# Differential attention tiles mixed by a ratio, with the row scale put on the weighed outputs

**Profile.** One profiled execution on the slowest core, in us unless ns is written; L12 is line 12 of the kernel. 1 busy time (PEld: TensorE's weight loads), 2 busy tenths in 40 slices (PEclk: granted clock), 3 DMA queues, 4 the chain that ended last, 5 costly groups with the idle time before them and its releaser, 6 DMA issues.

```text
span 331.5 us, 5764 instructions; the slowest of 8 cores (319.2 to 331.5 us)
## 1 busy us (share of the span) xinstructions
PE 319.5 (96%) x1916; PEld 223.9 (68%) x1916; DVE 254.6 (77%) x496; ACT 260.7 (79%) x577; POOL 222.3 (67%) x207
## 2 busy tenths in 40 slices
PE   7999999999899999999999999999999999999994
PEld 7788788887566665556556556556557788888883
DVE  4876988885889998888989888786776666666663
ACT  3878888886789997999999999997772477777761
POOL 2545677994699897899888889878941535555510
PEclk9999999999988888888888888888889999999999
DMA  5686655330700000000000000000000003333001
GB/s 160 175 218 162 159 161 160 95 95 3 182 10 2 0 2 1 2 0 2 0 4 0 2 0 4 0 2 0 2 0 4 0 2 95 95 95 97 1 0 33
DMA packets 21535, 16.77 MB, mean 51 GB/s; under 512 B 3289, under 2 KB 17410, under 8 KB 21506
## 3 DMA queue, kind: packets, MB, share of 16 engines
q1 hardware_dynamic: 21506, 16.41, 18.4%
HBM read 16.14 MB, written 0.26 MB: 49 GB/s over the span
## 4 chain that ended last, share of the span: by engine, by line
PE 82%; DVE 11%; ACT 3%; POOL 2%; issue 1%; DVEq 0%; POOLq 0%; ACTq 0%
PE psA L1015 15%; PE psO L1049 10%; PE psA L35 9%; PE psA L36 8%; PE psA L39 8%; PE psT L35 5%; PE psT L39 5%; PE psT L36 5%; PE psM L35 4%; DVE neg_max L634 4%; PE psT L1037 4%; PE psM L39 2%; PE psM L36 2%; PE psT L892 2%; DVE e L641 1%; ACT e L826 1%
## 5 line engine op out<-in xcount | busy, mean ns | idle before, releaser
L634 DVE TENSOR_REDUCE neg_max<-psA 128x1 f32<-128x512 f32 x128 | 82.0, 682 | 16.4 <-PE psA L1015 15.9
L826 ACT ACTIVATE e<-psA,neg_max 128x512 f32<-128x512 f32 x128 | 87.1, 695 | 2.8 <-DVE neg_max L634 2.5
L566 DVE TENSOR_TENSOR e<-psA,e 128x512 f32<-128x512 f32 (+1 forms) x68 | 44.9, 660 | 34.7 <-PE psA L39 29.0
L474 POOL TENSOR_TENSOR e<-e 128x512 f32<-128x512 f32 x48 | 62.5, 1303 | 5.6
L763 ACT ACTIVATE e<-psA 128x512 f32<-128x512 f32 (+1 forms) x68 | 38.9, 572 | 24.3 <-PE psA L39 22.0
L468 POOL TENSOR_SCALAR e<-e,recips 128x512 f32<-128x512 f32 x48 | 44.2, 921 | 16.3 <-DVE recips L638 16.1
L446 POOL TENSOR_TENSOR wd_lo<-raw_d,wd_hi 128x512 fp32r<-128x512 f32 x15 | 20.3, 1354 | 31.1 <-ACT wd_hi L747 30.3
L833 ACT ACTIVATE room<-psT 128x512 f32<-128x512 f32 x60 | 36.6, 610 | 5.6 <-PE psT L1037 5.3
L1015 PEld LDWEIGHTS psA<-k_hi,q_hi 64*128 64x128 f32 x128 | 13.2, 204 | 40.1 <-ACT e L826 22.1
L1049 PE MATMUL psO<-room,v_sb 128*64 128x512 f32 x112 | 35.2, 721 | 0.8
L1015 PE MATMUL psA<-k_hi,q_hi 64*128 64x512 f32 x128 | 35.2, 546 | 0.3 <-ACT e L826 0.2
(11 more groups left out here) (192 smaller groups left out, 740.3 us busy)
## 6 DMA issues: line engine op xcount, KB each, us to landing
raw_g<-in_L_ffn_Wg_dram SPq DMA_DIRECT2D x16, 256.0 KB, 3.1
raw_u<-in_L_ffn_Wu_dram SPq DMA_DIRECT2D x16, 256.0 KB, 3.8
raw_d<-in_L_ffn_Wd_dram SPq DMA_DIRECT2D x16, 256.0 KB, 4.7
room<-in_L_attn_Wq_dram SPq DMA_DIRECT2D x4, 256.0 KB, 6.6
room<-in_L_attn_Wk_dram SPq DMA_DIRECT2D x4, 256.0 KB, 7.1
room<-in_L_attn_Wv_dram SPq DMA_DIRECT2D x2, 256.0 KB, 5.6
room<-in_L_attn_Wo_dram SPq DMA_DIRECT2D x2, 256.0 KB, 5.5
x_a<-in_L_attn_X_dram SPq DMA_DIRECT2D x2, 128.0 KB, 2.7
```

The lines of the kernel that those rows point to most:

```text
L474: nc.gpsimd.tensor_tensor(e1[:, i % E1], e1[:, i % E1], e2[:, i % E2], ALU.add).then_inc(probs_pool, 1)
L566: nc.vector.tensor_tensor(hid[:, g % 2, at], psU[g % 2][:, at], gate[:, g % 2, at], ALU.mult).then_inc(hid_done, 1)
L634: nc.vector.tensor_reduce(neg_max[:, i % E1, n:n + 1], psA[i % 2][:, n], axis=AX_X, op=ALU.max, negate=True).then_inc(max_done, 1)
L826: nc.scalar.activation(e, psA[i % 2][:, n], ACT.Exp, bias=neg_max[:, i % E1, n:n + 1], accum_out=sums[:, i % E1, n:n + 1]).then_inc(exp_do ...
```

**Starting point.**

| what | value |
| --- | --- |
| time, median of 2 | 333.98 us (333.86 to 334.1) |
| profiled execution, its time and the span of its slowest core | 333.32 us, 331.5 us |
| spans of the 8 cores | cores 0 to 3 and 6 to 7: 319.2 to 320.5 us; cores 4 and 5: 331.5 and 331.0 us |
| mean granted TensorE clock | 0.996 to 1.000, and 0.908 and 0.907 on cores 4 and 5 |
| busy, share of the span: PE, PEld, DVE, ACT, POOL | 96%, 68%, 77%, 79%, 67% |

**Computes.**

```
x = x + 0.5 * ffn(layernorm(x))
x = x + attention(layernorm(x))          # differential attention, 16 heads of 64
x = x + 0.5 * ffn(layernorm(x))

# attention, for each head
A1 = Q1 @ K1.T / 8;  A2 = Q2 @ K2.T / 8
P = softmax(A1) - lam * softmax(A2)
O = P @ V
Y = concat(O) @ Wo + bo                  # then a layernorm and * 0.2
```

**Modification.** The first 56 of the 64 tiles (all pairs of heads but the last) are now mixed as E1 + c E2 with c = -lam s1/s2. GpSimd computes c, one value for a query, for each of them; on six tiles of eight it scales E2 by c and adds it, and on two (3 and 7 of eight) VectorE does both in one operation. VectorE scales no E2 there. The factor 1/s1 is put on the weighed outputs, where the queries lie along the row: SyncE stores the reciprocals of a head into a row in DRAM, and loads them again as a row that is spread over 64 partitions. VectorE multiplies psO by it into an SBUF tile, from which the high and the low half are then taken; the next pair may be weighed after that multiplication. The order of the loads is cut so that these transfers come between two uses of the ring of weights. The last eight tiles are mixed as before. The core of the diff, in this order: settings, SyncE, GpSimd, VectorE, ScalarE, TensorE.

```diff
+    RATIO = 2 * QT * LAST
     SCALED_V, SCALED_LESS, MIXED_V = (0, 2), (2,), (3,)
+    RATIO_MIXED_V, RATIO_COPIED_V = (3, 7), ()
     def scaled_by_vector(i):
-        return i == SLOTS - 1 or i % QT in SCALED_V and i % (2 * QT) not in SCALED_LESS
+        return not by_ratio(i) and (i == SLOTS - 1 or i % QT in SCALED_V and i % (2 * QT) not in SCALED_LESS)
...
-    O_HIGH, O_LOW = (20, 15), (21, 16)
+    O_SCALE, O_HIGH, O_LOW = (20, 15), (20, 15), (21, 16)
...
+        def scale_out(h):
+            sp.wait_ge(recip_done, (h + 1) * QT)
+                sp.dma_start(scale_rows[h].rearrange("(t q) -> q t", q=P), recips[:, h * QT:(h + 1) * QT, 0]).then_inc(rows_out, DMA)
+        def scale_in(h):
+            g, n = divmod(h, 2)
+            sp.wait_ge(rows_out, (h + 1) * DMA)
+            if g >= 2:
+                sp.wait_ge(o_scale_done, g - 1)
+            sp.dma_start(row_scale[n * D:(n + 1) * D, g % 2], scale_rows[h:h + 1].to_broadcast([D, S])).then_inc(rows_in, DMA)
+        for h in range(2 * LAST):
+            scale_out(h)
+            scale_in(h)
...
+        def mix_by_ratio(i):
+            pool.wait_ge(recip_done, i + 1)
+            nc.gpsimd.tensor_scalar(ratios[:, i:i + 1], sums[:, i, 0:1], recips[:, i, 1:2], minus_lam[:], ALU.mult, ALU.mult).then_inc(ratio_done, 1)
+            if not mixed_by_vector(i):
+                pool.wait_ge(ratio_done, i + 1)
+                nc.gpsimd.tensor_scalar(e2[:, i % E2], e2[:, i % E2], ratios[:, i:i + 1], 1.0, ALU.mult, ALU.mult).then_inc(e2_pool, 1)
+                pool.wait_ge(*e2_scaled(i))
+                nc.gpsimd.tensor_tensor(e1[:, i % E1], e1[:, i % E1], e2[:, i % E2], ALU.add).then_inc(probs_pool, 1)
...
+        def mix_by_ratio(i):
+            dve.wait_ge(ratio_done, i + 1)
+            nc.vector.scalar_tensor_tensor(e1[:, i % E1], e2[:, i % E2], ratios[:, i:i + 1], e1[:, i % E1],
+                                           ALU.mult, ALU.add).then_inc(probs_dve, 1)
+        def scale_o(g):
+            dve.wait_ge(pv_done, g + 1)
+            dve.wait_ge(rows_in, 2 * (g + 1) * DMA)
+            nc.vector.tensor_tensor(o_scaled[:, g % 2], psO[:], row_scale[:, g % 2], ALU.mult).then_inc(o_scale_done, 1)
         def low_o(g):
             dve.wait_ge(o_hi_done, g + 1)
-            nc.vector.scalar_tensor_tensor(o_lo[g], psO[:], bv_s[:, g:g + 1], f32(o_hi[g]), ALU.add, ALU.subtract).then_inc(o_lo_done, 1)
+            nc.vector.scalar_tensor_tensor(o_lo[g], o_scaled[:, g % 2], bv_s[:, g:g + 1], f32(o_hi[g]), ALU.add, ALU.subtract).then_inc(o_lo_done, 1)
...
                     reciprocals(past)
+                if (g := pair_due(i, O_SCALE)) is not None:
+                    scale_o(g)
...
         def high_o(g):
-            act.wait_ge(pv_done, g + 1)
-            nc.scalar.activation(o_hi[g], psO[:], ACT.Identity, bias=bv_s[:, g:g + 1]).then_inc(o_hi_done, 1)
+            act.wait_ge(o_scale_done, g + 1)
+            nc.scalar.activation(o_hi[g], o_scaled[:, g % 2], ACT.Identity, bias=bv_s[:, g:g + 1]).then_inc(o_hi_done, 1)
...
             if kt == 0:
-                wait(pe, o_lo_done, g)
+                wait(pe, o_scale_done, g)
```

More of the change, by code:

```diff
@@ L116, in program @@
     v_sb = m.sb("v_sb", [P, J, H, D])
-    neg_max, sums, recips = m.sb("neg_max", [P, E1, 2]), m.sb("sums", [P, E1, 2]), m.sb("recips", [P, E1, 2])
+    neg_max, sums = m.sb("neg_max", [P, E1, 2]), m.sb("sums", [P, SLOTS, 2])
+    recips, ratios = m.sb("recips", [P, SLOTS, 2]), m.sb("ratios", [P, SLOTS])
+    row_scale, o_scaled = m.sb("row_scale", [P, 2, S]), m.sb("o_scaled", [P, 2, S])
+    scale_rows = nc.dram_tensor("scale_rows", [H, S], F32).ap()
     e1, e2 = m.sb("e1", [P, E1, S]), m.sb("e2", [P, E2, S])
@@ L163, in program @@
         m.sem(n) for n in ("e1_scaled", "e2_dve", "e2_pool", "probs_dve", "probs_pool"))
+    ratio_done, rows_out, rows_in, o_scale_done = (m.sem(n) for n in ("ratio_done", "rows_out", "rows_in", "o_scale_done"))
     probs_T, copied_act, copied_dve = m.sem("probs_T"), m.sem("copied_act"), m.sem("copied_dve")
@@ L341, in kept, with by_ratio, mixed_by_vector, scaled_by_pool @@
         return probs_kq[:, h % HB, :, qt * P:(qt + 1) * P].rearrange("p k (n q) -> p k n q", q=D)
+    RATIO = 2 * QT * LAST
     SCALED_V, SCALED_LESS, MIXED_V = (0, 2), (2,), (3,)
+    RATIO_MIXED_V, RATIO_COPIED_V = (3, 7), ()
     COPIED_V = (SLOTS - 3,)
+    def by_ratio(i):
+        return i < RATIO
+    def mixed_by_vector(i):
+        return i % (2 * QT) in RATIO_MIXED_V if by_ratio(i) else i % QT in MIXED_V
     def scaled_by_vector(i):
-        return i == SLOTS - 1 or i % QT in SCALED_V and i % (2 * QT) not in SCALED_LESS
+        return not by_ratio(i) and (i == SLOTS - 1 or i % QT in SCALED_V and i % (2 * QT) not in SCALED_LESS)
+    def scaled_by_pool(i):
+        return not (mixed_by_vector(i) if by_ratio(i) else scaled_by_vector(i))
     def copied_by_vector(i):
-        return i in COPIED_V
-    def mixed_by_vector(i):
-        return i % QT in MIXED_V
+        return 2 * QT <= i < RATIO and i % (2 * QT) in RATIO_COPIED_V or i in COPIED_V
     def count(which, i):
-        return sum(s % QT in which for s in range(i + 1))
+        return sum(which(s) for s in range(i + 1))
     def pool_mixed(i):
-        return i + 1 - count(MIXED_V, i)
+        return i + 1 - count(mixed_by_vector, i)
     def e2_scaled(i):
-        by_vector = sum(scaled_by_vector(s) for s in range(i + 1))
-        return (e2_dve, by_vector) if scaled_by_vector(i) else (e2_pool, i + 1 - by_vector)
+        return (e2_dve, count(scaled_by_vector, i)) if scaled_by_vector(i) else (e2_pool, count(scaled_by_pool, i))
     def mixed(i):
-        return (probs_dve, count(MIXED_V, i)) if mixed_by_vector(i) else (probs_pool, pool_mixed(i))
+        return (probs_dve, count(mixed_by_vector, i)) if mixed_by_vector(i) else (probs_pool, pool_mixed(i))
     block = ctx.enter_context(nc.Block())
@@ L414, in load_x @@
             sp.dma_start(x_a[:, tiles[half]], X_v[:, tiles[half]]).then_inc(x_in[half], DMA)
+        def scale_out(h):
+            sp.wait_ge(recip_done, (h + 1) * QT)
+            with nc.allow_non_contiguous_dma("one value of a partition to each place of a row"):
+                sp.dma_start(scale_rows[h].rearrange("(t q) -> q t", q=P), recips[:, h * QT:(h + 1) * QT, 0]).then_inc(rows_out, DMA)
[5 more added lines that the diff above has]
+            sp.dma_start(row_scale[n * D:(n + 1) * D, g % 2], scale_rows[h:h + 1].to_broadcast([D, S])).then_inc(rows_in, DMA)
         load_x(0)
@@ L427, in _ @@
                 load_biases()
-        for u in range(NE + RING, PASSES * NE):
+        for u in range(NE + RING, NE + 2 * RING):
+            load_use(u)
+        for h in range(2 * LAST):
+            scale_out(h)
+            scale_in(h)
+        for u in range(NE + 2 * RING, PASSES * NE):
             load_use(u)
@@ L461, in feed_forward @@
                     split_attention(A_PIECES.index(A_STEP[c - 1]), A_STEP[c - 1])
+        def mix_by_ratio(i):
[6 more added lines that the diff above has]
+                nc.gpsimd.tensor_tensor(e1[:, i % E1], e1[:, i % E1], e2[:, i % E2], ALU.add).then_inc(probs_pool, 1)
         def mix(i):
-            r1, r2 = recips[:, i % E1, 0:1], recips[:, i % E1, 1:2]
+            r1, r2 = recips[:, i, 0:1], recips[:, i, 1:2]
             pool.wait_ge(recip_done, i + 1)
@@ L471, in mix @@
             if not mixed_by_vector(i):
-                pool.wait_ge(e1_scaled, pool_mixed(i))
+                pool.wait_ge(e1_scaled, pool_mixed(i) - pool_mixed(RATIO - 1))
                 pool.wait_ge(*e2_scaled(i))
@@ L498, in _ @@
             if (past := slot_due(i, MIX)) is not None:
-                mix(past)
+                (mix_by_ratio if by_ratio(past) else mix)(past)
         for norm in (("y", 0, 0), ("z", 2, 0), ("y", 0, 1), ("z", 2, 1)):
@@ L637, in reciprocals @@
             dve.wait_ge(exp_done, 2 * i + 2)
-            nc.vector.reciprocal(recips[:, i % E1], sums[:, i % E1]).then_inc(recip_done, 1)
+            nc.vector.reciprocal(recips[:, i], sums[:, i]).then_inc(recip_done, 1)
             if scaled_by_vector(i):
                 dve.wait_ge(recip_done, i + 1)
-                nc.vector.tensor_scalar(e2[:, i % E2], e2[:, i % E2], recips[:, i % E1, 1:2], minus_lam[:],
+                nc.vector.tensor_scalar(e2[:, i % E2], e2[:, i % E2], recips[:, i, 1:2], minus_lam[:],
                                         ALU.mult, ALU.mult).then_inc(e2_dve, 1)
+        def mix_by_ratio(i):
+            dve.wait_ge(ratio_done, i + 1)
+            nc.vector.scalar_tensor_tensor(e1[:, i % E1], e2[:, i % E2], ratios[:, i:i + 1], e1[:, i % E1],
+                                           ALU.mult, ALU.add).then_inc(probs_dve, 1)
         def mix(i):
             dve.wait_ge(*e2_scaled(i))
-            nc.vector.scalar_tensor_tensor(e1[:, i % E1], e1[:, i % E1], recips[:, i % E1, 0:1], e2[:, i % E2],
```

(15 more changed lines are left out.)

**Outcome.** The edit cost 45.3% of the run time.

The changed kernel takes 486.35 us (median of 11 runs, 480.9 to 502.58) where the kernel before takes 333.96 us (10 runs): a ratio of 1.4531, with a 95% interval of 1.443 to 1.4632. The profiled execution took 483.46 us; core 7 was the slowest. Some executions run some per cent longer with a part of the cores at a lower granted clock; ratios and intervals leave them out (so 1.4531 is not quite 486.35 / 333.96), and of the two runs of the experiment with one tile the 353.29 us is one of them. The forecast was 332.8 us.

A forecast was written before the change was run, and what follows sets the result against it. The prediction took TensorE on the slowest core, at granted clock 0.81, to bound attention. It named 1.5 us from releasing psO earlier, but summed 334.0 less 1.2 us to 332.8 us, range 330.5 to 334.6.

The forecast's parts named there:

- E1: Not a run: the operand mixed with E2; its 0.93 us scaling was to leave POOL on six tiles of eight.
- The bound by engine: Attention on the slowest core: TensorE bounds it at granted clock 0.81, busy 39.73 us of 40.
- The round trip through DRAM: Reciprocals stored to DRAM and loaded again: at least six tiles of 2.4 us, about 14 us, before use.
- The way to the other side: Single-value DMA exceeds 14 us, VectorE stalls at multiplications: 1 us or more per pair, 341 us; slower by over 2%: 0.05.
- The gain of the rest: Whole kernel: 334.0 less 1.2 us, with TensorE's matmuls unchanged and slack for POOL.
- an earlier release of psO: Weighing the next pair: psO released one tile earlier saves 0.21 us once in eight tiles, seven times, 1.5 us.
- its figure for VectorE: VectorE loses three scalings of 0.64 us, gains one 0.67 us multiplication: 1.2 us less in eight tiles, off the path.
- the ratio of one column: POOL, six tiles of eight: a one-column ratio replaces the 0.93 us scaling of E1, giving slack TensorE does not wait for.

The follow-up runs named there:

- the experiment with one tile: Changed kernel, but each store takes one tile's reciprocals of four (128 writes of 4 bytes) and loads read Wo: 338.77 and 353.29 us; kernel before 328.04.

**Why the prediction was wrong.**

The main cause of the 152 us lost is the time that each store of the reciprocals to DRAM needs to land: 512 single values of 4 bytes, side by side. It takes about 20 us, on core 7 from 17.5 to 23.5 us for each of the 14 heads. It costs in two ways. Two stores per pair of heads, one behind the other in one queue, are 41 us against the 19.3 us in which eight tiles run, so VectorE stood 107.6 us on core 7 at its multiplications. And while a store was landing, ScalarE stood another 41.5 us at operations that need none of its data; together this is 149.1 of the 150.2 us by which the span grew. With the stores alone left out the kernel took 327.9 us, against 331.66 us for the kernel before on that chip. With all the stores and all their 528 packets kept, but the values 256 bytes apart, it took 327.78 us. In both, the second kind of stop is gone too. So neither the mixing by a ratio, nor the multiplication of psO, nor the loads by themselves, nor the count of the packets costs the time.

**The bound by engine: right for the kernel before, and not what decided.** The forecast read TensorE at 39.73 us of 40 on the slow core as the bound. After the change it is busy 9 to 29 us of 40 on core 7, since it waits.

**The round trip through DRAM: the step that failed.** The forecast gave it at least six tiles of 2.4 us, about 14 us, took it to be done by then, and so put it at nothing in the sum. The time of one store was not priced from any row; none of the rows of before holds a store of single values. It measured 20 us, more than the 14 us. But that alone was not it. Only the last pair has so few tiles (seven by the kernel's own lags); the others have twelve, some 29 us, and on core 7 the first of the seven multiplications waited for no row. What failed is that the round trip was taken as a latency with a date, not as a resource: SyncE may issue the load only when the store has landed, and the next head's store only after that load. The rate counts then, 41 us for 19.3, and the delay grows with each pair. Slack of any number of tiles at the start would be used up. With the two stores of a pair overlapped, both landed after 25.3 us, VectorE waited only 1.4 us for its row on the slowest core, and the kernel took 392.99 us, 93 us less than with one after the other.

**What no step of it had: stops of engines that need nothing from the store.** The 392.99 us are still 61 us above the kernel before on that chip (331.66). ScalarE stood 51.1 us there in twelve stops of up to 7.4 us, at copies of turned tiles whose matmuls had ended 2.5 to 8.5 us before, until TensorE's signal came at a moment that no instruction in the profile fits. With one tile's 128 values to a store the kernel took 338.77 us against 328.04, with 12.0 us of such stops on the slowest core. They stand in the three kernels with neighbouring single values, on every core, and in none of the other five: not in the kernel before, without the stores, with wider writes, or with the values 256 or 16 bytes apart. So the slow stores bring them. How is not shown. One thing in the traces fits: the packets that load the program's own instructions took 0.3 to 8.8 us on core 7 while the stores ran (median 3 us, 97 to 389 us of the span), where those of the kernel before took 0.3 to 1.5 us (97 to 255 us, all cores). With wider writes they took up to 3.0 us and no engine stopped. An engine may have stood for want of its next instructions; no run separates this from another cause.

**The way to the other side: the right mechanism at a wrong size.** The forecast named as a doubt just this, the DMA of single values taking longer than 14 us with VectorE standing still in order, gave slower by over 2% a chance of 0.05, and priced it at 1 us or more a pair, 341 us. VectorE stood 107.6 us in six waits, 17.9 us each on the mean. The mis-sized term is the loss per pair; 41 - 19.3 = 21.7 us is what two stores of the measured 20 us give, and from one multiplication of psO to the next it was 40.4 us, against 17.8 us between the matching operations before.

The Trainium skill, DMA: Bandwidth & Descriptors, Rules for kernel authors, says that a strided last dimension becomes one descriptor per element. The trace agrees: 528 packets for 512 values. The same page, Specifications, says that below 512 bytes a transfer does a read-modify-write. No run here shows that as such. What the runs show is that neither the small size nor the number is enough to make a store slow: 512 writes of 4 bytes at a step of 16 bytes made SyncE wait 2.6 us, side by side about 20 us.

**The gain of the rest: right in direction, its size not settled.** The forecast worked out 1.5 us for an earlier release of psO (0.21 us, seven times) and then took 1.2 us off without a word on the rest; 1.2 us is its figure for VectorE, which it had called off the path. With the stores left out the gain was 331.66 - 327.9 = 3.8 us (ratio 0.989, 0.987 to 0.9909). On another chip, with the values 16 bytes apart, it was 0.4 us (327.62 against one run of 328.04), which is no difference: the kernel before alone ran from 333.2 to 334.13 us in ten runs on the first chip. In the former, VectorE and GpSimd had 3 and 2 us of slack more in 40 us than an unthrottled core before. TensorE had no wait left at the weighing of v, where it had 2.7 us in six waits on core 0 before. ScalarE was then busy 40.00 us of 40, so it is the bound there. How the 3.8 us split over the parts stays open; there is no trace of the kernel before on that chip. For GpSimd the forecast counted the ratio of one column as nothing and left out that GpSimd now scales E2 on six tiles of eight where it did on five. A ratio takes 0.475 us, and the engine's busy time fell by 10.0 us (222.3 to 212.3), where 42 scalings of 0.93 us are 39 us. That cost nothing here, as TensorE does not wait for it.

**Left open.** How much of the 20 us comes from eight cores storing at the same time wasn't tried. What makes writes within 16 bytes of each other slow is not shown either, only that they are and that it grows by about 33 ns a write, by an estimate from two points. What releases ScalarE from its stops is open as well.

**What to carry to other kernels.**

Ask of a transfer in a loop how often per period it runs and whether the next waits for it, before asking how much slack the first one has. A slow store can also stop engines that do not need it, so hiding it behind slack is not enough (392.99 us with the rows no longer waited for). Don't scatter single words side by side into DRAM: give each partition's piece 16 bytes as one write (about 3.6 us for 128 of them) or step the words 16 bytes apart (about 3 us for 512), and put no in-order engine's wait on a transfer whose landing no trace has shown. Neither way was run with the wanted values, and no run loaded stepped words back, so what that load costs is not shown.

**What the runs showed of the hardware.**

- A store of 2 KB as 512 writes of 4 bytes side by side took 17.5 to 23.5 us to land on core 7, from the issue to the issue of what waited (medians of 17.1 to 20.2 us over the eight cores). The same 512 writes 256 bytes apart took 2.9 to 3.5 us in the two shown, and 128 writes of 16 bytes side by side 3.6 us. 128 writes of 4 bytes side by side took 7.2 and 7.5 us on one core, and made SyncE wait 8.5 us on the mean on another.
- The share of the DMA engines doesn't show it: 18.2% of the span (481.7 us) with the slow stores, 20.9% (326.0 us) with the quick ones, which is 87.7 and 68.1 us. The difference of 19.6 us stands against 14 stores that land 17 us later each, 238 us in all. The stores wait more than they work: of the store issued on core 7 at 96.85 us all 528 packets start within 1.3 us and last 9 ns at most each, and the load behind it is released at 114.3 us.
- Two such stores to different rows of 2 KB overlap: 25.3 us for both.
- While such stores land, ScalarE and VectorE can stand at operations whose matmuls have ended: ScalarE 41.5 us on core 7, 51.1 us in twelve stops with two stores at once; on no core of the kernels without slow stores.
- TensorE's granted clock was lower in windows where it stood more: 0.88 with 29.38 us busy of 40, 0.76 with 20.43 and 0.64 with 9.24 (1.00 is 2.4 GHz). The other windows do not lie on one line: 0.71 with 24.38 us busy (180 to 220 us). The weighing matmuls took 772 ns in place of 721.
